# Moving the first matmul stage from the end of a loop step to its start

## The chip, the core and the metric

The kernel runs on one core of one Trainium2 chip. A core has a matrix engine (TensorE), a vector engine (VectorE), an activation engine (ScalarE), a general one (GpSimd) and one that issues transfers (SyncE). Each has its own instruction stream with a sequencer of its own, and they wait for each other through semaphores. The metric is the time of one execution on the device, in microseconds (us).

## What is computed

A message-passing step of a graph network. Each of 400,000 edges carries 64 features; a gated two-layer network turns them into a message, the messages are summed by the edge's destination node, and 12,500 nodes are updated and normalized. `dst` is sorted.

```python
def _gated_mlp(x, W1, b1, W2, b2, G1, g1, G2, g2):
    h = jax.nn.silu(x @ W1 + b1)
    h = jax.nn.silu(h @ W2 + b2)
    g = jax.nn.silu(x @ G1 + g1)
    g = jax.nn.sigmoid(g @ G2 + g2)
    return h * g

messages = _gated_mlp(edge_attr_64, W1, b1, W2, b2, G1, g1, G2, g2)   # 400000 x 64
summed = jax.ops.segment_sum(messages, dst, num_segments=12500)
out = _layernorm(x + (x + summed), axis=-1)                           # 12500 x 64
```

All of it is float32.

## The kernel before

The edges are cut into 392 chunks of 1024 (`CHUNKS`), two halves of 512 on the two halves of the partitions. Every chunk passes five stages on four engines:

- `first` on TensorE (`L613` on): the features times W1 and G1, into the tile `p_first`, of which there is one. Four matmuls of 512 columns in the source stand as eight in the trace, since a float32 matmul is recorded twice.
- `hidden` on ScalarE (`L366`): the activation of `p_first`, into one of two `hidden` tiles.
- `second` on TensorE: four bias matmuls (`L631`), then 32 matmuls of 64 columns (64 in the trace, `L639`) that multiply by W2 and G2, into one of two `p_second` tiles. ScalarE makes `silu` and `gate` of it (`L370`, `L371`).
- the message and a one-hot matrix of destinations on VectorE (`L419`, `L412`).
- `segment` on TensorE (`L651`): message times one-hot, 16 matmuls (32 in the trace), which sums a chunk's messages within a window of 48 nodes. VectorE copies the result out, GpSimd adds it to the running sums in `sums`.

The chunks are software-pipelined. Each engine runs `pipeline` (`L54`) with its own `step`: some steps written out ahead of the loop, a loop `Fori` (`L59`) over j = 1 to 96 with four steps in its body (`BODY` chunks), and some written out behind it. Nothing but the order of the statements in `step` and the semaphores sets the order of the work. `LEAD` is the number of extra steps at each end: a step is numbered by its chunk c = 4j + s, and one whose stages would work on chunks that don't exist issues nothing.

On TensorE a step c issues `second` for chunk c + 1, `segment` for chunk c - 1 and `first` for chunk c + 3, in this order. Ahead of each stage it waits: `second` for `hidden_ready`, `silu_ready` and `gate_ready`; `segment` for `onehot_ready`, `msg_ready` and `sums_staged`; `first` for `x_loaded` of its input slot and for `hidden_ready`, which says that `p_first` has been read. Every stage also counts a semaphore at its start (`first_begun` at `L615`, `second_begun` at `L627`, `seg_begun` at `L646`). Inside the loop the values waited for depend on j, so the sequencer works them out in registers, in instructions shown as `ALU_OP` or `FUSED_REGOPS`; an `ALU_OP` can carry a wait too. A wait alone is an `EVENT_SEMAPHORE`. Waits put through the helper `wait` have its line, `L53`; the wait for `x_loaded` is `L674`.

SyncE loads the inputs of `first` into four slots `x_in`, each as soon as `first` of four chunks earlier is done. After the pipeline TensorE asks whether any chunk was too wide for a window (`L172`, not the case here), and the last part folds the sums, adds the nodes and normalizes.

Of the kernel before, what the change touches and what calls it, by code (L numbers as in the profile page):

```python
# [22 lines left out]
NODES_PAD = BLOCKS * P  # L23
SUM_COLS = -(-NODES_PAD // WINDOW) * WINDOW
HEAD = 2 * BODY
LEAD = 3
SLOTS = 4
NODE_LOADS = 7
SCALE = D // 2
# [12 lines left out]
def build(nc, x_nodes, x_edges, dst_halves, dst_tiles, first_weights, second_weights, b_first, b_second, out):  # L42
# [3 lines left out]
    def exists(c):  # L46

        return not isinstance(c, int) or 0 <= c < CHUNKS

    def wait(eng, sem, value):  # L50

        if not isinstance(value, int) or value > 0:
            eng.wait_ge(sem, value)  # L53

    def pipeline(eng, step):

        for s in range(-LEAD, BODY):
            step(0, s)
        with eng.Fori(1, CHUNKS // BODY - 1) as j:  # L59
            for s in range(BODY):  # L60
                step(j, s)
        for s in range(BODY + LEAD):
            step(CHUNKS // BODY - 1, s)

    with ExitStack() as ctx:
# [6 lines left out]
        def sem(name):  # L72
            return ctx.enter_context(nc.semaphore(name))
# [58 lines left out]
        x_loaded = [sem(f"x_loaded{s}") for s in range(SLOTS)]  # L132
# [13 lines left out]
        first_done, hidden_ready = sem("first_done"), sem("hidden_ready")  # L146
# [15 lines left out]
        def folded(f):  # L162

            return p_second[f // 2 % 2][:, f % 2, :, :].rearrange("p t d -> p (t d)")

        def sweep(eng, chunk_work, sems, before=None, after=None, settle=None):

            eng.wait_ge(most_ready, 1)  # L170
            most = eng.value_load(most_span[0:1, 0:1])
            with eng.If(most > WINDOW - 1):  # L172
                if before:
                    before()
                eng.wait_ge(chunk_span_ready, 1)
                with eng.Fori(0, CHUNKS) as c:
                    wide = eng.value_load(chunk_span[0:1, bass.ds(c, 1)])
                    with eng.If(wide > WINDOW - 1):
                        chunk_work(c)
                    with eng.Else():  # L180
                        settle(c) if settle else eng.drain()
                        for sem, by in sems:
                            eng.sem_inc(sem, by)
                if after:
                    after()
# [413 lines left out]
        @block.tensor  # L599
        def _(pe):  # L600
            def keep_warm(n):

                for _ in range(n):
                    pe.matmul(p_first[:, 0, :], warm_rows[:, :],  # L604
                              warm_rows[:, :].rearrange("p (o n) -> p o n", o=1).broadcast_to([P, TILES, P]),
                              start=True, stop=True, skip_group_check=True)

            pe.wait_ge(warm_rows_ready, 1)
            keep_warm(11)
            pe.wait_ge(w1_in, 16)  # L610

            def first(s, first_done):


                pe.sem_inc(first_begun, 1)  # L615
                for h in range(2):
                    rows = slice(D * h, D * h + D)
                    for o in range(2):
                        to = slice(D * o, D * o + D)
                        last = pe.matmul(p_first[to, h, :], w1g1[rows, to], x_in[s % SLOTS][rows, :],  # L620
                                         start=True, stop=True)
                last.then_inc(first_done, 1)

            def second(s, second_done):


                pe.sem_inc(second_begun, 1)  # L627
                for o in range(2):
                    rows = slice(D * o, D * o + D)
                    for m in range(2):  # L630
                        pe.matmul(p_second[s % 2][D * m:D * m + D, o, :, :], bias_ones[rows, :],  # L631
                                  bias_rows[rows, :].rearrange("p (o n) -> p o n", o=1).broadcast_to([D, 2 * TILES, D]),
                                  start=True, stop=False, skip_group_check=True)
                for t in range(2 * TILES):
                    edges = slice(t * D, t * D + D)
                    for o in range(2):
                        rows = slice(D * o, D * o + D)
                        for h in range(2):
                            last = pe.matmul(p_second[s % 2][D * h:D * h + D, o, t, :], hidden[s % 2][rows, h, edges],  # L639
                                             w2g2[rows, :], start=False, stop=True, skip_group_check=True)  # L640
                last.then_inc(second_done, 1)

            def segment(s, seg_done):


                pe.sem_inc(seg_begun, 1)  # L646
                for t in range(2 * TILES):
                    to = slice(D * (t % 2), D * (t % 2) + D)
                    for h in range(2):
                        edges = slice(D * h, D * h + D)  # L650
                        last = pe.matmul(p_seg[to, h, 0:WINDOW], msg[s % 2][edges, t, :], onehot[s % 2][edges, t, :],  # L651
                                         start=(t < 2), stop=(t >= 2 * TILES - 2), skip_group_check=True)
                last.then_inc(seg_done, 1)

            def step(j, s):
                c = j * BODY + s
                if exists(c + 1):
                    if isinstance(j, int) and c == -1:
                        pe.wait_ge(bias_ones_ready, 5)
                        pe.wait_ge(bias_step, 8)  # L660
                        pe.wait_ge(w2_in, 16)
                    pe.wait_ge(hidden_ready, c + 2)
                    wait(pe, silu_ready, c)
                    wait(pe, gate_ready, c)
                    second(s + 1, second_done)
                if exists(c - 1):
                    if isinstance(j, int) and c == CHUNKS:
                        keep_warm(10)
                    pe.wait_ge(onehot_ready, c)
                    pe.wait_ge(msg_ready, c)  # L670
                    wait(pe, sums_staged, c - 1)
                    segment(s - 1, seg_done)
                if exists(c + 3):
                    pe.wait_ge(x_loaded[(s + 3) % SLOTS], j * 16 + 16 * ((s + 3) // SLOTS + 1))  # L674
                    wait(pe, hidden_ready, c + 3)
                    first(s + 3, first_done)

            pipeline(pe, step)

            def chunk_work(c):  # L680
                pe.wait_ge(w_x, c * 16 + 32)
                first(0, w_first)
                pe.wait_ge(w_hidden, c + 1)
                second(0, w_second)
                with pe.Fori(0, WINDOWS) as w:
                    n = c * WINDOWS + w
                    pe.wait_ge(w_msg, c + 1)
                    pe.wait_ge(w_onehot, n + 1)
                    pe.wait_ge(w_added, n + 1)
                    segment(0, w_seg)  # L690

            sweep(pe, chunk_work, [(w_first, 1), (w_second, 1), (w_seg, WINDOWS)],
                  before=lambda: pe.wait_ge(sums_added, HALVES),
                  after=lambda: pe.wait_ge(swept, 1))

            keep_warm(4)
            pe.wait_ge(consts, 5)
            pe.wait_ge(sums_added, HALVES)
            for f in range(FINALS):
                if f >= 4:  # L700
                    pe.wait_ge(y_ready, f - 3)
                for b in range(FINAL):
                    n = f * FINAL + b

                    last = pe.matmul(folded(f)[:, b * D:b * D + FOLD], sums[:, n * P:(n + 1) * P], fold[:, :],  # L705
                                     start=True, stop=True, skip_group_check=True)
                last.then_inc(fold_done, 1)
# [35 lines left out]
```

## Time and profile before

| what | value |
|---|---|
| median of 3 runs | 1058.69 us (1057.98 to 1060.34) |
| the profiled execution | 1058.69 us, span of its instructions 1056.9 us |
| mean granted TensorE clock | 0.991 of full speed |
| TensorE matmuls busy | 1033.6 us, 98% of the span |
| ScalarE, VectorE, GpSimd busy | 876.1, 629.7 and 357.7 us |

The profile is of one execution. PE is TensorE's matmuls, PEld its weight loads, ACT ScalarE, DVE VectorE, POOL GpSimd; PEldq and ACTq are the sequencers. L59 is line 59 of the kernel. Busy time of PE is a union of matmuls whose ends are modelled and which overlap, so distances between starts tell more than ends do.

### The profile page before, as it was taken

What the parts mean: (1) busy time and instruction counts of PE and PEld (TensorE: products, weight loads), DVE (VectorE), ACT (ScalarE), POOL (GpSimd) and SP (SyncE); (2) the same over time, 40 slices, a digit from 0 to 9 for tenths busy, and PEclk for the clock granted to TensorE, in tenths of its full rate; (3) what the DMA queues carried; (4) which work ended last, traced back from release to release, by engine and by line L of the source; (5) the groups of instructions that cost most, each with busy time, mean ns of one, the idle gap of its engine ahead of it and who ended that gap; (6) DMA issues with size and microseconds to landing.
All of it is one profiled execution on the core that took longest, in us unless ns stands there. A gap on an engine that the chain in (4) does not pass through costs nothing.

```text
span 1056.9 us, 99940 instructions
## 1 busy us (share of the span) xinstructions
PE 1033.6 (98%) x42557; PEld 805.7 (76%) x42558; DVE 629.7 (60%) x1541; ACT 876.1 (83%) x1208; POOL 357.7 (34%) x824
## 2 busy tenths in 40 slices
PE   7899999999999999999999999999999999999977
PEld 4677777777777777777777777777777777777767
DVE  4466565655656565666656565565656656565647
ACT  4588888888888888888888888888888888888834
POOL 6233333333333333333333333333333333333324
PEclk8999999999999999999999999999999999999989
DMA  6633333333333333333333333333333333333303
GB/s 165 256 108 99 107 101 102 106 101 108 99 107 101 103 106 101 107 99 108 101 104 104 101 107 99 109 100 104 105 101 107 99 108 100 104 105 101 107 4 123
DMA packets 61374, 113.04 MB, mean 107 GB/s; under 512 B 7873, under 2 KB 9923, under 8 KB 61116
## 3 DMA queue, kind: packets, MB, share of 16 engines
q1 hardware_dynamic: 60908, 112.65, 37.2%
q8 instruction: 13, 0.21, 0.1%
q10 hardware_dynamic: 448, 0.13, 0.1%
q14 instruction: 5, 0.04, 0.0%
HBM read 109.54 MB, written 3.22 MB: 107 GB/s over the span
## 4 chain that ended last, share of the span: by engine, by line
PE 95%; DMA 3%; DVE 1%; SPq 1%; issue 0%; ACT 0%; DVEq 0%
PE p_second L639 34%; PE p_first L620 33%; PE p_seg L651 18%; PE p_second L631 8%; PE p_second L705 2%; DMA dst_h<-dst_halves 1%; DMA dst_t<-dst_tiles 1%; DMA row_span_scratch<-row_span 1%; DVE ends L517 0%; DVE ends L505 0%; DMA row_spans<-row_span_scratch 0%; DMA base_span_scratch<-base_span 0%; SPq L199 0%; PE p_first L604 0%; SPq L243 0%
## 5 line engine op out<-in xcount | busy, mean ns | idle before, releaser
L340 POOL TENSOR_TENSOR sums<-sums,staged 128x48 f32 x784 | 330.9, 422 | 675.7 <-DVE staged L445 600.9
L366 ACT ACTIVATE hidden<-p_first,b1g 128x1024 f32<-128x1024 f32 x392 | 437.0, 1115 | 126.9 <-PE p_first L620 121.4
L639 PEld LDWEIGHTS p_second<-w2g,hidden 64*64 64x64 f32 x25088 | 465.2, 135 | 98.7 <-issue 81.7
L639 PE MATMUL p_second<-w2g,hidden 64*64 64x64 f32 x25088 | 448.8, 218 | 0.0
L620 PE MATMUL p_first<-x_in,w1g 64*64 64x512 f32 x3136 | 429.4, 605 | 5.2 <-issue 5.0
L445 DVE COPY staged<-p_seg 128x96 f32<-128x96 f32 x392 | 101.0, 258 | 390.0 <-PE p_seg L651 388.8
L419 DVE SCALAR_TENSOR_TENSOR msg<-gate,silu 128x512 f32<-128x512 f32 x392 | 294.3, 751 | 2.0 <-ACT gate L371 2.0
L651 PE MATMUL p_seg<-onehot,msg 64*64 64x48 f32 x12544 | 267.2, 219 | 10.2 <-DVE staged L445 7.5
L370 ACT ACTIVATE silu<-p_second 128x512 f32<-128x512 f32 x392 | 234.0, 597 | 22.1 <-PE p_second L639 2.6
L651 PEld LDWEIGHTS p_seg<-onehot,msg 64*64 64x64 f32 x12544 | 231.1, 134 | 11.4 <-issue 11.2
L371 ACT ACTIVATE gate<-p_second 128x512 f32<-128x512 f32 x392 | 232.2, 592 | 0.0
L412 DVE TENSOR_TENSOR onehot<-iota,rel 128x384 f32<-128x384 f32 x392 | 215.2, 549 | 0.1
L631 PE MATMUL p_second<-bias_rows,bias_ones 64*64 64x512 bf16 x1568 | 167.9, 377 | 0.0
L631 PEld LDWEIGHTS p_second<-bias_rows,bias_ones 64*64 64x64 bf16 x1568 | 60.2, 106 | 120.7 <-issue 120.6
L620 PEld LDWEIGHTS p_first<-x_in,w1g 64*64 64x64 f32 x3136 | 94.8, 134 | 7.8 <-issue 7.8
L475 DVE TENSOR_TENSOR rel<-dst_t,base (+1 forms) x98 | 25.4, 260 | 5.0 <-DMA dst_t<-dst_tiles 5.0
L400 ACT ACTIVATE sq<-x_n 128x448 f32<-128x448 f32 x14 | 8.1, 576 | 22.7 <-DVE x_n L575 22.7
L705 PEld LDWEIGHTS p_second<-fold,sums 128*128 128x128 f32 x196 | 23.9, 204 | 0.4 <-issue 0.3
L489 DVE TENSOR_SCALAR x_n<-x_n,x_sum (+1 forms) x98 | 23.8, 243 | 0.0
L705 PE MATMUL p_second<-fold,sums 128*128 128x96 f32 x196 | 23.7, 287 | 0.0
L482 DVE TENSOR_REDUCE x_sum<-x_n (+1 forms) x98 | 20.2, 206 | 3.4 <-DMA x_n<-x_nodes 3.4
L190 POOL TENSOR_TENSOR x_n<-x_n,stat 128x448 f32<-128x448 f32 x13 | 12.2, 937 | 15.7 <-DVE stat L588 15.7
(45 smaller groups left out, 66.7 us busy)
## 6 DMA issues: line engine op xcount, KB each, us to landing
x_in<-x_edges SPq DMA_DIRECT2D x392, 256.0 KB, 2.7
x_n<-x_nodes SPq DMA_DIRECT2D x7, 448.0 KB, 7.8
out<-x_n SPq DMA_DIRECT2D x14, 224.0 KB, 1.9
dst_t<-dst_tiles SPq DMA_DIRECT2D x1, 1552.0 KB, 7.7
dst_h<-dst_halves SPq DMA_DIRECT2D x1, 896.0 KB, 12.5
dst_h<-dst_halves SPq DMA_DIRECT2D x1, 672.0 KB, 9.4
base<-base_span_scratch SPq DMA_DIRECT2D x2, 97.0 KB
w1g<-w_first ACTq DMA_DIRECT2D x1, 64.0 KB, 3.2
```

Of the source, the lines that this page charges most:

```text
L340: pool.tensor_tensor(sums[:, bass.ds(at[h], WINDOW)], sums[:, bass.ds(at[h], WINDOW)], staged[s % 2][:, h, :], ALU.add).then_inc(sums_adde ...
L366: act.activation(hidden[s % 2][:, :, :], p_first[:, :, :], ACT.Silu, bias=b1g1[:, 0:1])\
L370: act.activation(silu[s % 2][:, :, :], p_second[s % 2][:, 0, :, :], ACT.Silu).then_inc(silu_ready, 1)
L371: act.activation(gate[s % 2][:, :, :], p_second[s % 2][:, 1, :, :], ACT.Tanh, scale=0.5).then_inc(gate_ready, 1)
L412: dve.tensor_tensor(onehot[s % 2][:, :, :], iota[:, :].rearrange("p (o w) -> p o w", o=1).broadcast_to([P, 2 * TILES, WINDOW]), relative.r ...
L419: dve.scalar_tensor_tensor(msg[s % 2][:, :, :], gate[s % 2][:, :, :], 1.0, silu[s % 2][:, :, :], ALU.add, ALU.mult).then_inc(msg_ready, 1)
L445: dve.tensor_copy(staged[s % 2][:, :, :], p_seg[:, :, 0:WINDOW]).then_inc(sums_staged, 1)
L620: last = pe.matmul(p_first[to, h, :], w1g1[rows, to], x_in[s % SLOTS][rows, :], start=True, stop=True)
L631: pe.matmul(p_second[s % 2][D * m:D * m + D, o, :, :], bias_ones[rows, :], bias_rows[rows, :].rearrange("p (o n) -> p o n", o=1).broadcast ...
L639: last = pe.matmul(p_second[s % 2][D * h:D * h + D, o, t, :], hidden[s % 2][rows, h, edges], w2g2[rows, :], start=False, stop=True, skip_g ...
L651: last = pe.matmul(p_seg[to, h, 0:WINDOW], msg[s % 2][edges, t, :], onehot[s % 2][edges, t, :], start=(t < 2), stop=(t >= 2 * TILES - 2), ...
L705: last = pe.matmul(folded(f)[:, b * D:b * D + FOLD], sums[:, n * P:(n + 1) * P], fold[:, :], start=True, stop=True, skip_group_check=True)
```

## The change

`first` moves from the end of TensorE's step to its start. There it works on chunk c + 2 in place of c + 3, with its waits changed to suit, and `LEAD` goes from 3 to 2.

```diff
-LEAD = 3
+LEAD = 2
...
             def step(j, s):
                 c = j * BODY + s
+                if exists(c + 2):
+                    pe.wait_ge(x_loaded[(s + 2) % SLOTS], j * 16 + 16 * ((s + 2) // SLOTS + 1))
+                    wait(pe, hidden_ready, c + 2)
+                    first(s + 2, first_done)
                 if exists(c + 1):
...
                     segment(s - 1, seg_done)
-                if exists(c + 3):
-                    pe.wait_ge(x_loaded[(s + 3) % SLOTS], j * 16 + 16 * ((s + 3) // SLOTS + 1))
-                    wait(pe, hidden_ready, c + 3)
-                    first(s + 3, first_done)
```

## Rows read from the trace of the kernel before

**Rows 1.** The page, busy time in us, share of the span, instructions.

```profile
PE 1033.6 (98%) x42557; PEld 805.7 (76%) x42558; DVE 629.7 (60%) x1541; ACT 876.1 (83%) x1208; POOL 357.7 (34%) x824
```

**Rows 2.** Stretches of the span: length, busy us of each engine, granted clock, DMA.

```profile
core 0: us, PE busy (x) PEld busy (x) DVE busy (x) ACT busy (x) POOL busy (x), PEclk, DMA share, GB/s
...
33.00:37.00 4.00, 4.00 (x91) 2.51 (x87) 2.07 (x4) 1.11 (x1) 1.59 (x4) 0.57 1.04 412
...
45.00:1008.00 963.00, 963.00 (x41075) 751.34 (x41071) 580.24 (x1425) 836.51 (x1141) 321.07 (x760) 1.00 0.37 103
```

**Rows 3.** Timeline of TensorE's matmuls in one iteration: start, length, line, tiles.

```profile
501.23 1.08 PE L620 MATMUL p_first<-x_in,w1g 64*64 64x512 f32 x8
502.10 0.42 PE L631 MATMUL p_second<-bias_rows,bias_ones 64*64 64x512 bf16 x4
...
503.34 0.68 PE L651 MATMUL p_seg<-onehot,msg 64*64 64x48 f32 x32
503.82 1.08 PE L620 MATMUL p_first<-x_in,w1g 64*64 64x512 f32 x8
504.69 0.42 PE L631 MATMUL p_second<-bias_rows,bias_ones 64*64 64x512 bf16 x4
...
505.84 0.68 PE L651 MATMUL p_seg<-onehot,msg 64*64 64x48 f32 x32
506.38 1.09 PE L620 MATMUL p_first<-x_in,w1g 64*64 64x512 f32 x8
...
511.36 1.09 PE L620 MATMUL p_first<-x_in,w1g 64*64 64x512 f32 x8
```

**Rows 4.** Timeline of the weight loads there; in brackets the idle time before.

```profile
501.90 0.14 PEld L631 LDWEIGHTS p_second<-bias_rows,bias_ones 64*64 64x64 bf16 x4 [0.47 <-issue]
...
503.31 0.59 PEld L651 LDWEIGHTS p_seg<-onehot,msg 64*64 64x64 f32 x32
...
504.26 0.16 PEld L631 LDWEIGHTS p_second<-bias_rows,bias_ones 64*64 64x64 bf16 x4 [0.25 <-issue]
...
506.35 0.24 PEld L620 LDWEIGHTS p_first<-x_in,w1g 64*64 64x64 f32 x8
...
508.82 0.24 PEld L620 LDWEIGHTS p_first<-x_in,w1g 64*64 64x64 f32 x8
...
512.06 0.14 PEld L631 LDWEIGHTS p_second<-bias_rows,bias_ones 64*64 64x64 bf16 x4 [0.49 <-issue]
```

**Rows 5.** TensorE's sequencer by line: ns least/median/most, first and last start in us.

```profile
L670 PEldq EVENT_SEMAPHORE  x1: 51/51/51, 503.0 to 503.0; - x1
...
L674 PEldq FUSED_REGOPS  x1: 37/37/37, 503.5 to 503.5; - x1
...
L674 PEldq ALU_OP  x1: 32/32/32, 506.1 to 506.1; - x1
...
L53 PEldq ALU_OP  x1: 32/32/32, 508.6 to 508.6; - x1
...
L615 PEldq EVENT_SEMAPHORE  x1: 51/51/51, 508.7 to 508.7; - x1
```

**Rows 6.** The loop's own instructions (L59) over the whole span, same columns.

```profile
L59 PEldq FUSED_REGOPS  x96: 50/50/50, 27.0 to 998.2; - x96
...
L59 ACTq COMPARE_BRANCH  x96: 40/45/50, 42.5 to 1005.3; - x96
...
L59 PEldq ALU_OP  x96: 32/32/32, 45.2 to 1007.9; - x96
L59 PEldq COMPARE_BRANCH  x96: 76/208/256, 45.3 to 1008.0; - x96
```

**Rows 7.** The same line at two back edges, around 501 and 511 us.

```profile
L59 PEldq ALU_OP  x1: 32/32/32, 501.2 to 501.2; - x1
...
L59 PEldq ALU_OP  x1: 32/32/32, 511.4 to 511.4; - x1
```

**Rows 8.** Timeline of TensorE's matmuls behind the loop's entry.

```profile
32.65 1.15 PE L651 MATMUL p_seg<-onehot,msg 64*64 64x48 f32 x32 [3.30 <-DVE staged L445]
```

**Rows 9.** The sequencer's branch at L172, behind the pipeline.

```profile
L172 PEldq COMPARE_BRANCH  x1: 457/457/457, 1024.4 to 1024.4; - x1
```

## The prediction, made before the changed kernel ran

> **What bounds the kernel now.** I read the page first, then the stretches, then one loop iteration row by row. TensorE is busy 98% of the span, ScalarE as the next 83% [rows 1]. In the stretch from 45 to 1008 us, which is the loop from its second iteration to its end, TensorE is busy 963.00 of 963.00 us at a granted clock of 1.00 [rows 2]. So nothing but TensorE's own stream sets the time there, and every pause put into that stream is paid in full. The reader should see that "busy" hides short pauses, since ends of matmuls are modelled: they show only in the distances between starts. These are in [rows 3]. A `first` stage takes 0.87 us from its start to that of the next stage (503.82 to 504.69), a `second` with its bias matmuls 1.15 (504.69 to 505.84), a `segment` 0.48 (503.34 to 503.82). One `second` takes 1.24 (502.10 to 503.34) and one `segment` 0.54 (505.84 to 506.38): 0.09 and 0.06 us of pause.
>
> What makes these two pauses? Ahead of each stage TensorE's sequencer works off waits and register sums. It can do so while the array still runs what was issued, so this costs nothing as long as it takes less time than is still queued. The plain entry into `first` has two such instructions, the `L53` one at 508.6 and the `L615` one, and the first weight load follows at 508.82 with no pause. The long entry into `first` has three, the first of them `L674` at 506.1, and its load comes at 506.35, with the 0.06. The long entry into `segment` has three, from `L670` at 503.0, and its load comes at 503.31, with the 0.09 [rows 4, 5]. With starts rounded to 0.1 us, entry less pause is 0.14 to 0.24 us for the one and 0.17 to 0.27 for the other. So the work queued ahead covers 0.17 to 0.24 us: I take **0.20**, which is two instructions of about 0.1 us. What goes beyond it is paid.
>
> **The change part by part.** *The order of the stages* stays as it is. Before, a step issues second(c+1), segment(c-1), first(c+3); after, first(c+2), second(c+1), segment(c-1). Written one after the other, with the head starting one step later, both give first 0, first 1, second 0, first 2, second 1, first 3, second 2, segment 0, first 4 and so on. No matmul is added, removed or reordered. `first(c+2)` waits for the same values of `x_loaded` and `hidden_ready` as this chunk's `first` did before, so loads of `x_in` and their issue by SyncE come out alike: 0. *`LEAD` 2 in place of 3*: the step dropped at the head did nothing on ScalarE and VectorE (their first works are at c = -1 and c = -2), and the dropped last one did nothing on any engine: 0.
>
> *The loop's back edge* is what moves. It stood between `first` and `second`; now it stands between `segment` and `first`. It consists of an `ALU_OP`, a `COMPARE_BRANCH` and a `FUSED_REGOPS` of 32, 208 and 50 ns on TensorE's sequencer, 96 of each [rows 6]. From the start of the `ALU_OP` to the first weight load behind it, through two more instructions that wait, it is 501.2 to 501.90 and 511.4 to 512.06 [rows 4, 7]. Rounding leaves 0.65 to 0.75 by the one and 0.61 to 0.71 by the other; I take 0.67. Today this is free. The work that hides it is `first` itself: its eight 512-column matmuls take 0.87 us while their loads are issued at once, and also without a back edge the next loads wait 0.25 us for room; with it they wait 0.47 [rows 4], and the matmuls of `second` start 0.87 us behind those of `first` either way (501.23 to 502.10, 503.82 to 504.69) [rows 3].
>
> After the change the cover is what is left of `segment`, 0.20 us. Behind the branch queue the two waits of `first`; for them waits the whole array. The count stays at five instructions if the base sum at the loop's head (`FUSED_REGOPS`, `L59`) serves the first wait: 0.67 - 0.20 = 0.47 us of pause. The sum for `x_loaded` now made in `L674` (`FUSED_REGOPS` at 503.5 [rows 5]) may come on top, or both sums and waits may shrink to one instruction less: 0.1 us either way, so 0.37 to 0.57. I take the middle, since that entry at 503.5 holds what the new one needs behind the branch: one register sum, a wait with a sum, a wait.
>
> There are 96 branches, of which 95 go back. 95 x 0.47 = 44.7 us, with 35.2 and 54.2 as bounds. The exit has a shorter branch (76 ns is the least in [rows 6]): 0.13 us less than the others and no base sum, about 0.2 us of pause, once. The entry into the loop comes at 27 us, shortly ahead of TensorE's idle 3.30 us for VectorE [rows 8]: 0. The two pauses of 0.09 and 0.06 stay: the sums that make them belong to chunk numbers, which the new body needs as well. ScalarE, busy 836.5 of the 963 us [rows 2], gets its input late by the same 0.47 and can't give it back: TensorE has no other wait that an earlier result would shorten.
>
> Profiled span 1056.9, its own time 1058.69, which is also the median of the three runs. 1058.7 + 44.7 + 0.2 = **1103.6 us**.
>
> One figure of the branch is disputed. The row has 208 ns for the branch on TensorE, where ScalarE's takes 45 [rows 6]. The Trainium skill, Advanced Engine Details and Errata, section Control Flow Timing, gives a compare-and-branch about 108 ns. By it the pause would be an estimated 0.37 us and the time 1094; the rows decide, and the sum goes by 208.
>
> **The rivals.** *A deeper cover (7%).* If the sequencer could run a whole `segment` ahead, 0.48 us would be covered: 0.19 left, 95 x 0.19 = 18 us, 1077. For it speaks that nothing in the source limits it; against it that three instructions already cause a pause. The Trainium skill, same page, section Engine Queue Depths, gives TensorE 64 places, which would hold one `segment` (32 loads and 32 matmuls by rows 3 and 4). By that the two pauses of rows 3 should not be there; the trace disagrees.
>
> *No change (3%).* The matmul order is identical, so if the sequencer's 0.67 us were covered at any place, 1058.7. It needs more than three times the cover read above.
>
> *Faster (2%).* The two entries of three instructions lose one each, because the sums at the loop's head, now made for `first`, serve them too: 95 x 0.15 = 14 us, 1044, if the back edge were covered. It decides only from a cover of 0.52 us on (0.67 - 0.15); below that the back edge costs more than they give.
>
> *A dearer branch (6%).* The 208 ns were measured behind a `first`; the one branch behind a `segment` in this trace, `L172`, took 457 ns, though it also waits for a value [rows 9]. With 0.25 us more, 95 x 0.72 = 68 us, 1127.
>
> *The clock (2%).* If the pause lowered the granted clock and each `first` behind it ran at half speed, 0.87 us would be added 95 times to the above, 1186. After the idle 3.30 us the clock was 0.57 [rows 2, 8]; 0.47 is a seventh of that, and the pauses of 0.09 and 0.06 leave it at 1.00 [rows 2].
>
> **How the numbers follow.** The forecast has 80%, its own range by one instruction more or less 1094 to 1113. Eight in ten needs a little of the neighbours on both sides: 1088 to 1118. A measurement of this kernel tells 0.2% (2 us) from no change. Only the case faster lies below, 2%; no change 3%; the rest, 95%, is slower.
>
> **What would show it.** Right: one `first` in four starts 0.9 to 1.0 us behind the start of its `segment` instead of 0.48, and the loads of `first` there are shown with an idle of about 0.4 us by issue, some 95 times; in the others nothing changes; an iteration of four chunks takes 10.6 us in place of 10.13 (501.23 to 511.36 [rows 3]); the bias loads' idle of 0.47 falls to 0.25; the granted clock stays 1.00. Wrong: a pause under 0.3 us (the cover is deeper than two instructions), a branch that no longer takes 208 ns, or a longer `second` or `segment` elsewhere in the iteration.

## The result, and the profile after

The changed kernel takes 1110.02 us (median of 4 runs, 1108.18 to 1111.19) against 1058.84 us (4 runs, 1057.98 to 1060.34): 4.8% slower, ratio 1.0481 with a 95% interval from 1.0465 to 1.0498. That is 51.2 us more. The forecast was 1103.6 us, 44.9 more, with 1088 to 1118 as its range: the sign and the mechanism hold, the size is 6.4 us short. The profiled execution took 1110.97 us, its span is 1109.2.

The page first, answering to [rows 1].

```profile
PE 1057.6 (95%) x42557; PEld 821.4 (74%) x42558; DVE 629.8 (57%) x1541; ACT 875.6 (79%) x1208; POOL 357.9 (32%) x824
```

The same number of matmuls in a longer span: the share of TensorE falls from 98% to 95%. ScalarE, VectorE and GpSimd are busy as long as before, so no engine got more work. The stretch of the loop, with the same columns as [rows 2]:

```profile
45.00:1060.00 1015.00, 988.30 (x41072) 767.22 (x41066) 580.49 (x1427) 835.96 (x1141) 321.32 (x760) 1.00 0.35 98
```

TensorE was never idle in the loop before; now 26.7 us of it show as idle, at a granted clock that is still 1.00. The other half of the loss hides behind modelled ends, as the starts tell. One iteration of TensorE's matmuls, with the columns of [rows 3]:

```profile
504.05 0.68 PE L651 MATMUL p_seg<-onehot,msg 64*64 64x48 f32 x32
505.01 1.09 PE L620 MATMUL p_first<-x_in,w1g 64*64 64x512 f32 x8 [0.28 <-issue]
505.89 0.42 PE L631 MATMUL p_second<-bias_rows,bias_ones 64*64 64x512 bf16 x4
...
507.15 0.68 PE L651 MATMUL p_seg<-onehot,msg 64*64 64x48 f32 x32
507.63 1.08 PE L620 MATMUL p_first<-x_in,w1g 64*64 64x512 f32 x8
...
509.65 0.68 PE L651 MATMUL p_seg<-onehot,msg 64*64 64x48 f32 x32
510.19 1.09 PE L620 MATMUL p_first<-x_in,w1g 64*64 64x512 f32 x8
511.07 0.42 PE L631 MATMUL p_second<-bias_rows,bias_ones 64*64 64x512 bf16 x4
...
512.24 0.68 PE L651 MATMUL p_seg<-onehot,msg 64*64 64x48 f32 x32
...
515.69 1.09 PE L620 MATMUL p_first<-x_in,w1g 64*64 64x512 f32 x8 [0.28 <-issue]
```

One `first` in four starts 0.96 us behind its `segment` (504.05 to 505.01) where the others start 0.48 (507.15 to 507.63) or, at the long entry known from before, 0.54 behind it (509.65 to 510.19). The iteration takes 10.68 us (505.01 to 515.69) in place of 10.13. What stands in the pause is told by TensorE's sequencer, whose rows have the columns of [rows 5]; first the loop's own instructions at this back edge and over the span, then the two that follow.

```profile
L59 PEldq ALU_OP  x1: 32/32/32, 504.3 to 504.3; - x1
L59 PEldq COMPARE_BRANCH  x1: 207/207/207, 504.4 to 504.4; - x1
L59 PEldq FUSED_REGOPS  x1: 50/50/50, 504.7 to 504.7; - x1
...
L59 PEldq COMPARE_BRANCH  x96: 76/208/253, 45.1 to 1059.9; - x96
...
L53 PEldq FUSED_REGOPS  x1: 37/37/37, 504.8 to 504.8; - x1
...
L615 PEldq EVENT_SEMAPHORE  x1: 51/51/51, 504.9 to 504.9; - x1
```

Five instructions from 504.3 on, as forecast, with the branch at 207 ns here and 208 ns in the median, as before. The weight loads of `first` come last:

```profile
504.98 0.24 PEld L620 LDWEIGHTS p_first<-x_in,w1g 64*64 64x64 f32 x8 [0.38 <-issue]
505.46 0.15 PEld L631 LDWEIGHTS p_second<-bias_rows,bias_ones 64*64 64x64 bf16 x4 [0.25 <-issue]
```

From the `ALU_OP` it is 0.68 us to the load (504.98 less 504.3, rounded to 0.1). The cover can be read there too: of the `segment` ahead, 13 loads and 15 matmuls start only after that `ALU_OP`, the last of them 0.22 us after it, at 95 of the 96 branches. And the bias loads, whose idle time at a back edge was 0.47 [rows 4], are back at the 0.25 that they have elsewhere: the branch has left its cover.

### The profile page after: what moved, and what is told of

Its sections match the earlier page's. It is cut to its first block, busy times and chain, and to the rows that moved or that the text cites. A ratio compares the mean times of both kernels' runs of the same rounds, so it can differ in the third digit from the quotient of the medians.

```text
span 1109.2 us, 99844 instructions
## 1 busy us (share of the span) xinstructions
PE 1057.6 (95%) x42557; PEld 821.4 (74%) x42558; DVE 629.8 (57%) x1541; ACT 875.6 (79%) x1208; POOL 357.9 (32%) x824
## 4 chain that ended last, share of the span: by engine, by line
PE 93%; issue 3%; DMA 3%; DVE 1%; SPq 0%; ACT 0%; DVEq 0%
PE p_first L620 33%; PE p_second L639 32%; PE p_seg L651 18%; PE p_second L631 7%; PE p_second L705 2%; DMA dst_h<-dst_halves 1%; DMA dst_t<-dst_tiles 1%; DMA row_span_scratch<-row_span 1%; DVE ends L505 0%; SPq L199 0%; DMA row_spans<-row_span_scratch 0%; PE p_first L604 0%; DMA base_span_scratch<-base_span 0%; DVE ends L517 0%; SPq L243 0%
```

## The experiments

Times are medians, and a difference is to the runs of the kernel before on the same chip (1059.1 us for the first four below, 1059.9 for the one with all three sums early, 1060.1 for the other four). Three questions: is it the sequencer's instructions behind a `segment` that cost, and only there; is it `first` and its wait for ScalarE instead; and does less of them give time back? The expectations call it the cover theory that the sequencer's instructions cost only what goes beyond the work that TensorE still has queued, about 0.20 us behind a `segment` or a `second` and 0.87 behind a `first`.

**One instruction more ahead of every `first`** of the kernel before:

```diff
                     wait(pe, hidden_ready, c + 3)
+                    pe.sem_inc(first_begun, 1)
                     first(s + 3, first_done)
```

> The kernel before, with one more semaphore count of the sequencer ahead of each first stage, 392 in all. Cover theory (only about 0.20 us of work is queued ahead when a segment stage has been issued): each of the four first stages of an iteration starts 0.07 to 0.10 us later, 95 x 0.34 to 0.40 = 32 to 38 us, 1091 to 1097 us. Deep-cover theory (a whole segment stage of 0.48 us is ahead): nothing, 1059. Theory that first is held by its wait for hidden: nothing, 1059.

1108.73 us, ratio 1.0457 (1.0435 to 1.0480), 49.6 us more. The direction and the place are those of the cover theory; a deep cover and a wait for `hidden` are out. The size is above: starts in its timeline show what one count costs.

```profile
501.86 0.67 PE L651 MATMUL p_seg<-onehot,msg 64*64 64x48 f32 x32
502.45 1.09 PE L620 MATMUL p_first<-x_in,w1g 64*64 64x512 f32 x8
...
504.48 0.67 PE L651 MATMUL p_seg<-onehot,msg 64*64 64x48 f32 x32
505.07 1.09 PE L620 MATMUL p_first<-x_in,w1g 64*64 64x512 f32 x8
```

0.59 us in place of 0.47 to 0.48, 0.12 for one instruction; the expectation went by 0.07 to 0.10.

**One instruction more ahead of every `second`**, so behind `first`, where the back edge of the kernel before stands:

```diff
+                    pe.sem_inc(second_begun, 1)
                     second(s + 1, second_done)
```

> The kernel before, with one more semaphore count ahead of each second stage, that is behind first, where the back edge stands in the kernel before. Cover theory: first covers 0.87 us, the back edge with one more instruction takes about 0.77, so nothing changes: 1057 to 1061 us. A theory by which every sequencer instruction of TensorE costs about 0.1 us wherever it stands: 392 x 0.1 = 39 us, 1098.

1060.62 us, ratio 1.0007 (0.9990 to 1.0023): no difference that can be measured. The same instruction, as often (either trace has 392 instructions more than that of the kernel before), costs 50 us ahead of `first` and nothing behind it. This and the run above carry the explanation: what the sequencer does costs time or not by how much work TensorE still has queued meanwhile.

**The back edge between `second` and `segment`.** The body is turned once more, the order of the matmuls kept, here as a difference to the changed kernel:

```diff
-LEAD = 2
+LEAD = 3
...
-                if exists(c + 2):
...
-                    first(s + 2, first_done)
-                if exists(c + 1):
...
-                    second(s + 1, second_done)
                 if exists(c - 1):
...
                     segment(s - 1, seg_done)
+                if exists(c + 3):
...
+                    first(s + 3, first_done)
+                if exists(c + 2):
...
+                    second(s + 2, second_done)
```

> The same order of all matmuls, the loop's body turned so that the back edge stands between second and segment. Cover theory: second ends in short matmuls as segment does, so 0.20 us is covered; behind the branch stand one register sum, a wait, a wait with a sum and a wait, some 0.79 us in all, so the start of segment there pauses 0.6 us in place of 0.09: 95 x 0.5 = 47 us, 1102 to 1111 us. Theory that it is first, and its wait for hidden, that the back edge delays: 1059.

1115.49 us, ratio 1.0521 (1.0495 to 1.0547), 56.4 us more. Here `first` doesn't stand behind the branch, and the time is lost all the same.

```profile
499.42 1.14 PE L639 MATMUL p_second<-w2g,hidden 64*64 64x64 f32 x64
500.90 0.69 PE L651 MATMUL p_seg<-onehot,msg 64*64 64x48 f32 x32 [0.34 <-issue]
501.50 1.09 PE L620 MATMUL p_first<-x_in,w1g 64*64 64x512 f32 x8
...
502.60 1.14 PE L639 MATMUL p_second<-w2g,hidden 64*64 64x64 f32 x64
503.53 0.67 PE L651 MATMUL p_seg<-onehot,msg 64*64 64x48 f32 x32
```

From the main matmuls of `second` to `segment` it is 1.48 us at the branch (499.42 to 500.90) and 0.93 elsewhere (502.60 to 503.53): 0.55 of pause, 0.46 more than the 0.09 that this entry had before, where 0.5 more was expected. That the whole is 4 us above the range, and 9 above its middle, comes from the `first` behind it, which now starts 0.60 in place of 0.48 after its `segment` (500.90 to 501.50), 95 x 0.12 or 11 us: a three-instruction entry that was free before. Why it is no longer free isn't shown.

**Half as many back edges.** TensorE's loop of the changed kernel is written out over two iterations:

```diff
-            pipeline(pe, step)
+            for s in range(-LEAD, BODY):
+                step(0, s)
+            with pe.Fori(0, (CHUNKS // BODY - 2) // 2) as k:
+                for u in range(2):
+                    for s in range(BODY):
+                        step(k * 2 + 1 + u, s)
+            for s in range(BODY + LEAD):
+                step(CHUNKS // BODY - 1, s)
```

> The changed kernel with TensorE's loop written out over two iterations: 48 passes in place of 96, 47 of them with a back edge, all else as it is. Cover theory: half of the pauses lose the branch's three instructions (about 0.46 us), one register sum stays: 48 x 0.46 = 22 us less than the changed kernel, 1086 to 1090 us. Theory of a wait on another engine that stands ahead of the moved first: no change, 1110. Theory that a longer body is fetched again at every branch: slower than 1110.

1291.83 us, ratio 1.2189 (1.2155 to 1.2222): the last of the three theories, though not at every branch. The transfers of instructions (queue, packets, MB, share of 16 engines) were

```profile
q8 instruction: 13, 0.21, 0.1%
```

in the changed kernel and in the kernel before; here they are

```profile
q8 instruction: 151, 2.47, 0.9%
```

which is 138 packets more. The loop's branch (with the columns of [rows 5]) now takes up to 5.5 us:

```profile
L680 PEldq COMPARE_BRANCH  x48: 76/211/5532, 61.3 to 1238.0; - x48
```

Of the 47 branches that go back, 15 take about 5 us, every third one; the others take some 210 ns. Two passes show the two sides of it.

```profile
516.33 1.09 PE L620 MATMUL p_first<-x_in,w1g 64*64 64x512 f32 x8 [0.23 <-issue]
...
537.19 1.09 PE L620 MATMUL p_first<-x_in,w1g 64*64 64x512 f32 x8 [0.26 <-issue]
...
563.09 1.99 PE L620 MATMUL p_first<-x_in,w1g 64*64 64x512 f32 x8 [5.35 <-issue]
```

A pass that fetches nothing takes 20.86 us (516.33 to 537.19), 0.50 less than two iterations of the changed kernel (2 x 10.68): half of the back edges saves one pause, as the cover theory says. But the next branch is one of the long ones: the `first` behind it starts after 5.35 us of idle time, and takes 1.99 us in place of 1.09. The granted clock, the third figure from the end in the row below (columns of [rows 2]), is then 0.50, the lower of its two levels (1.2 GHz):

```profile
563.00:565.00 2.00, 1.91 (x12) 0.74 (x16) 0.00 (x0) 0.00 (x0) 0.00 (x0) 0.50 0.04 8
```

Such a pass takes some 34 us in place of 20.86; 15 of them make up about 195 us.

The Trainium skill, Runtime: NRT & Kernel Launch, section Instruction fetch mechanics, says that TensorE's instruction memory holds 2048 instructions, is refilled in blocks of 16 KiB, and that a taken branch whose target isn't in the window held must fetch it first. The trace agrees on the blocks: 2.26 MB in 138 packets are 16.4 KB each. By 2048 places this pass, of some 1,800 TensorE instructions in the trace, would have needed no fetch; there the trace disagrees.

**Fewer instructions behind the branch.** The changed kernel, in the loop, waits for `x_loaded` one stage earlier, where `first` covers it:

```diff
                 if exists(c + 2):
-                    pe.wait_ge(x_loaded[(s + 2) % SLOTS], j * 16 + 16 * ((s + 2) // SLOTS + 1))
+                    if isinstance(j, int):
+                        pe.wait_ge(x_loaded[(s + 2) % SLOTS], j * 16 + 16 * ((s + 2) // SLOTS + 1))
                     wait(pe, hidden_ready, c + 2)
                     first(s + 2, first_done)
...
                     wait(pe, gate_ready, c)
+                    if exists(c + 3) and (not isinstance(j, int) or j == 0 and s == BODY - 1):
+                        pe.wait_ge(x_loaded[(s + 3) % SLOTS], j * 16 + 16 * ((s + 3) // SLOTS + 1))
                     second(s + 1, second_done)
```

> The changed kernel, with the wait for x_loaded moved from ahead of first to ahead of the second before it, inside the loop. Cover theory: its register sum leaves the chain behind the branch (one instruction of about 0.1 us) and the long entry into first at chunk slot 0 loses its sum too (0.07): 95 x 0.17 = 16 us less than the changed kernel, 1092 to 1097 us. If the branch alone sets the pause and the instructions behind it cost nothing: 1110.

1086.32 us, ratio 1.0242 (1.0216 to 1.0268): 26.3 us above the kernel before where the changed one is 51.2 above, so 25 us come back. The expectation was 16, so the cover theory has the direction and not the size.

```profile
504.57 0.68 PE L651 MATMUL p_seg<-onehot,msg 64*64 64x48 f32 x32
505.39 1.09 PE L620 MATMUL p_first<-x_in,w1g 64*64 64x512 f32 x8
...
515.00 0.67 PE L651 MATMUL p_seg<-onehot,msg 64*64 64x48 f32 x32
515.81 1.09 PE L620 MATMUL p_first<-x_in,w1g 64*64 64x512 f32 x8
```

The start behind the branch comes after 0.82 us in place of 0.96, so 0.14 for the instruction that left, again more than 0.10. The iteration is 10.42 (505.39 to 515.81), 0.26 shorter: 0.14 here, 0.06 to 0.07 at the entry that lost its sum, and most of the rest at the entries into `segment` that had grown in the changed kernel (below).

**Sums made early in the kernel before.** Two waits are repeated one stage earlier, so that their register sums are made behind `first`:

```diff
                     wait(pe, gate_ready, c)
+                    if not isinstance(j, int) and s == 0:
+                        pe.wait_ge(sums_staged, c - 1)
+                    if not isinstance(j, int) and s == 1:
+                        pe.wait_ge(x_loaded[0], j * 16 + 32)
                     second(s + 1, second_done)
```

> The kernel before, with two waits repeated one stage earlier, ahead of second, so that their register sums are made while first runs. Cover theory: the pauses of 0.09 and 0.07 us per iteration go, and the entry into first at slot 3, which has three instructions and now comes without a pause ahead of it, gains one of 0.07: 95 x 0.09 = 9 us less, 1049 to 1052 us. If the pauses have another cause than the number of the sequencer's instructions: 1059.

1053.11 us, ratio 0.9922 (0.9900 to 0.9944), 7.0 us less and 1 us above the range expected. Of the two pauses of [rows 3] both are gone, and the new one has come at slot 3, where the `first` at 503.54 below starts 0.55 behind its `segment`:

```profile
500.97 1.08 PE L620 MATMUL p_first<-x_in,w1g 64*64 64x512 f32 x8
501.85 0.42 PE L631 MATMUL p_second<-bias_rows,bias_ones 64*64 64x512 bf16 x4
502.99 0.68 PE L651 MATMUL p_seg<-onehot,msg 64*64 64x48 f32 x32
503.54 1.09 PE L620 MATMUL p_first<-x_in,w1g 64*64 64x512 f32 x8
```

**All three sums early**, also in the kernel before:

```diff
-                    pe.wait_ge(hidden_ready, c + 2)
+                    if not isinstance(j, int) and s == 0:
+                        pe.wait_ge(x_loaded[3], j * 16 + 16)
+                        pe.wait_ge(sums_staged, c - 1)
+                    else:
+                        pe.wait_ge(hidden_ready, c + 2)
                     wait(pe, silu_ready, c)
                     wait(pe, gate_ready, c)
+                    if not isinstance(j, int) and s == 1:
+                        pe.wait_ge(x_loaded[0], j * 16 + 32)
                     second(s + 1, second_done)
```

> The kernel before, with all three sums that made a stage's entry longer than two instructions moved ahead of second: the waits for x_loaded of slots 3 and 0 and for sums_staged stand there once more, and at slot 0 second's own wait for hidden_ready, which the first before it has waited for already, is left out so that the chain behind the branch stays near 0.75 us. Cover theory: no pause of 0.07 to 0.09 us is left in the iteration; it takes 9.97 us in place of 10.13 and the whole 1042 to 1047 us. If the chain behind the branch now passes what first covers (about 0.8 us), the bias matmuls start late and it stays at 1050 or above.

1047.56 us, ratio 0.9875 (0.9855 to 0.9895): 12.3 us less than the kernel before, the fastest of all, 0.6 us above the range expected. In an iteration from 501.06 to 511.03 (9.97 us) no entry is long any more; each `first` starts 0.47 to 0.48 behind its `segment`:

```profile
500.59 0.68 PE L651 MATMUL p_seg<-onehot,msg 64*64 64x48 f32 x32
501.06 1.08 PE L620 MATMUL p_first<-x_in,w1g 64*64 64x512 f32 x8
...
503.08 0.68 PE L651 MATMUL p_seg<-onehot,msg 64*64 64x48 f32 x32
503.56 1.08 PE L620 MATMUL p_first<-x_in,w1g 64*64 64x512 f32 x8
...
511.03 1.08 PE L620 MATMUL p_first<-x_in,w1g 64*64 64x512 f32 x8
```

**No loop at all** on TensorE:

```diff
-            pipeline(pe, step)
+            for s in range(-LEAD, BODY):
+                step(0, s)
+            for j in range(1, CHUNKS // BODY - 1):
+                for s in range(BODY):
+                    step(j, s)
+            for s in range(BODY + LEAD):
+                step(CHUNKS // BODY - 1, s)
```

> TensorE's part without a loop: all 392 chunks written out, in the same order of matmuls. The kernel before and the changed one are the same program then. Cover theory: no back edge and no register sum, so no pause of 0.09 or 0.07 us either: 95 x 0.16 = 15 us less than the kernel before, 1042 to 1046 us. Rival from the run of the loop written out twice, whose instructions were fetched again: the stream of instructions is too slow to be fetched as it runs, and TensorE waits for it: above 1059, up to 1300 us.

1404.66 us, ratio 1.325 (1.3215 to 1.3286): the rival. The two kernels of this case would be one program here, so the order of the matmuls can't be their difference; but what the written-out stream saves in pauses it loses many times over while it is fetched:

```profile
q8 instruction: 341, 5.59, 1.6%
```

**The loop at another place in the instruction memory.** The changed kernel with 32 counts more ahead of the first stage:

```diff
             keep_warm(11)
+            for _ in range(32):
+                pe.sem_inc(seg_begun, 1)
             pe.wait_ge(w1_in, 16)
```

> The changed kernel with 32 semaphore counts more ahead of the first matmul stage, where TensorE waits for its input anyway: the loop's instructions stand 32 places further on, nothing else differs. If some hundredths of a microsecond of the iteration's 10.68 come from where its instructions lie in the instruction memory, its length changes by 0.02 to 0.08 us (2 to 8 us of the whole, either way). If they belong to the order of the work: 10.68 and 1110 us again.

1110.38 us, ratio 1.0476 (1.0448 to 1.0503), and an iteration of 10.66 us (506.56 to 517.22 between two starts of `first` behind the branch) for 10.68: 0.02 by its place, which the time of the whole doesn't show. So this shift moves only a small part of what the forecast missed; no other place was tried.

## Why the prediction was nearly right, point by point

- *TensorE's own stream bounds the loop, so that each pause is paid in full*: held. 95 x 0.55 us (10.68 less 10.13) are 52.3 us, and the profiled executions differ by as much (1110.97 less 1058.69).
- *The order of the matmuls and the work of the other engines stay*: held, by the counts and busy times on the page, and by the source: written out without a loop, both kernels give the same stream.
- *The back edge leaves the cover of `first` and comes into the open behind `segment`*: held. One more instruction costs 50 us ahead of `first` and nothing ahead of `second`; the back edge ahead of `segment` costs as much as ahead of `first`.
- *Five instructions behind the branch, 0.67 us, less 0.20 covered*: the count held, the pause was mis-sized a little. It is 0.49 us (0.96 less 0.47) for 0.47, which is 1.9 us of the whole. The cover of 0.20 held: by unrounded starts the chain from the `ALU_OP` to the load is 0.69 us, where it was 0.65 before, as the step from the branch to the next instruction takes 0.31 for 0.27. The bound of one instruction as 0.1 us was too narrow: a count costs 0.12 more ahead of `first`, and one that left behind the branch gave 0.14.
- *The two pauses stay and the rest of the iteration doesn't change*: this is the step that failed, and the prediction had named a longer `second` or `segment` elsewhere as a sign of being wrong. The long entry into `segment` grew from 1.24 to 1.26 us behind the start of its `second` (505.89 to 507.15), and another, of two instructions, from 1.15 to 1.17 (511.07 to 512.24). Each is 0.02, about 2 us of the whole; with the larger pause and about 0.01 that I can't place they make up the 6.4 us. The trace's unrounded starts narrow it down: at both entries the step from the instruction ahead to the count of `segment` (`L646`) takes 0.03 us more, 0.127 in place of 0.097 at the first and 0.146 in place of 0.116 at the second. The run at another place in memory kept both, while its step behind the branch fell back to 0.27 and the one ahead of the branch rose from 0.10 to 0.13; the run with one sum less behind the branch lost both. Why single steps of the same instructions take 0.03 to 0.05 us more stays open.
- *The rivals.* The deeper cover fell with the first run. The Trainium skill, Advanced Engine Details and Errata, section Engine Queue Depths, gives TensorE 64 places, with the remark that tiling complicates it (these matmuls are tiled, 64*64). By 64 one instruction more would have stayed hidden; the trace disagrees, as 0.12 us of it are paid at every `first`. The Trainium skill, same page, section Control Flow Timing, gives a compare-and-branch about 108 ns; the trace disagrees, with 208 ns as the median of the 96 on TensorE, before and after. The clock stayed at 1.00. No change and faster fell with the time; faster would also have needed shorter entries, and the long one into `first` still takes 0.54 us. The dearer branch didn't come here, but a body twice as long brought it.

## What to carry to other kernels

In these traces TensorE's sequencer spends 0.1 to 0.15 us on each wait, count and register sum ahead of a stage, and some 0.5 us on the loop's back edge. That was free behind the long matmuls (0.87 us of 512 columns); behind the short ones all beyond about 0.2 us was paid. So a loop on the bounding engine is cut where its longest instructions have just been issued, and register sums are made there too, by repeating or moving a wait that is already satisfied: here worth 1.2% on the kernel before. Busy shares show such pauses only in part (here 26.7 of 51.2 us); compare the distances between starts of the same stage, entry by entry. Writing a loop out to be rid of its back edge can cost far more than it saves: look at the packets of instructions first.

## What the runs showed of the hardware that was not expected

A loop body of 8 chunks on TensorE had its instructions fetched again (138 packets of 16 KB, at every third branch, waits of up to 5.7 us), where one of 4 had not. Instructions written out in a row weren't fetched fast enough either: 341 packets, 345 us more. In the stretch below TensorE waits 0.60 to 1.13 us at a time, and the profile names no other engine as the cause:

```profile
501.76 0.62 PE L639 MATMUL p_second<-w2g,hidden 64*64 64x64 f32 x27 [0.68 <-issue]
...
505.34 0.44 PE L639 MATMUL p_second<-w2g,hidden 64*64 64x64 f32 x10 [0.60 <-issue]
...
509.55 0.61 PE L651 MATMUL p_seg<-onehot,msg 64*64 64x48 f32 x26 [1.13 <-issue]
```

The Trainium skill, Runtime: NRT & Kernel Launch, section Instruction fetch mechanics, takes the cost of fetching a stream in order to be mostly hidden; the trace disagrees for this one, of short matmuls.
